# Two attention layers of a graph network: blocks of 625 edges in order, against windows of 32 destinations

**Profiler page.** How to read it: one execution, slowest core, us unless ns; L and a number is a source line. 1 busy time by engine, 2 the same in 40 slices (tenths; PEclk the granted TensorE clock), 3 DMA queues, 4 the chain that set the end, 5 groups by cost and what they waited for, 6 DMA issues and landing times. The chain is left out here.

```text
span 7682.6 us, 134719 instructions
## 1 busy us (share of the span) xinstructions
PE 5710.9 (74%) x34478; PEld 3951.1 (51%) x34478; DVE 4692.6 (61%) x9150; ACT 2129.5 (28%) x7963; POOL 4302.8 (56%) x3493
## 2 busy tenths in 40 slices
PE   1999599999999699999996877455555555555553
PEld 0887377777777455555555666233333333333332
DVE  2998366666666466666666831466556666666564
ACT  0444222222222244444441211222112222122121
POOL 1454244444444165555552410388888888888885
PEclk9999699999999755555556887577677777777776
DMA  2433333333333222121112355344343443344333
GB/s 58 148 142 150 81 85 84 83 84 85 85 85 84 34 38 37 37 37 36 37 35 76 117 234 210 97 65 65 63 64 65 65 64 63 64 64 65 62 65 49
DMA packets 553888, 606.87 MB, mean 79 GB/s; under 512 B 358102, under 2 KB 462378, under 8 KB 537709
## 3 DMA queue, kind: packets, MB, share of 16 engines
q0 software_dynamic: 214144, 221.98, 17.6%
q1 hardware_dynamic: 338491, 382.72, 15.8%
q10 hardware_dynamic: 1104, 0.36, 0.0%
HBM read 468.29 MB, written 136.84 MB: 79 GB/s over the span
## 5 line engine op out<-in xcount | busy, mean ns | idle before, releaser
L735 POOL DMA_INDIRECT gat_src_rows<-gat_rows,gat_idx x1650 | 1631.3, 989 | 1543.8 <-PE gat_ps_agg L807 964.4
L1332 POOL DMA_INDIRECT sums<-pairs_out,pairs_to_rows x825 | 1351.2, 1638 | 260.3 <-issue 230.8
L1488 DVE TENSOR_TENSOR pairs_prod<-pairs_ps_full,pairs_basis 125x512 f32<-125x512 f32 x825 | 566.0, 686 | 980.3 <-PE pairs_ps_full L1378 980.1
L1359 PE MATMUL pairs_ps_turn<-identb,pairs_src_rows 125*128 125x125 bf16 x1650 | 290.1, 270 | 1031.6 <-DMA pairs_src_rows<-pair_rows,pairs_idx 1031.6
L763 PE MATMUL gat_ps_e<-gat_pos,att 128*4 128x125 f32 (+1 forms) x4950 | 965.9, 310 | 73.1 <-ACT gat_pos L887 54.2
L1376 PE MATMUL pairs_ps_full<-w_stack,pairs_hid 128*125 128x512 bf16 x2475 | 971.0, 516 | 60.5 <-DVE pairs_prod L1488 60.1
L1321 POOL DMA_INDIRECT pairs_src_rows<-pair_rows,pairs_idx x825 | 838.3, 1016 | 254.3 <-issue 229.9
L1025 DVE TENSOR_TENSOR_SCAN gat_fore<-gat_reset,gat_carry,gat_logit 4x625 f32<-4x625 bf16 (+1 forms) x328 | 494.8, 1508 | 732.5 <-ACT gat_logit L875 591.1
L783 PE MATMUL gat_ps_m<-ident,gat_src_rows 125*128 125x125 f32 (+1 forms) x2475 | 749.9, 351 | 131.0 <-DVE gat_spread L955 80.6
L1409 ACT COPY pairs_hid<-pairs_ps_turn 128x250 bf16<-128x250 bf16 x825 | 305.4, 370 | 1640.8 <-PE pairs_ps_full L1378 1240.9
L1359 PEld LDWEIGHTS pairs_ps_turn<-identb,pairs_src_rows 125*128 125x128 bf16 x1650 | 206.6, 152 | 1055.5 <-issue 928.0
(11 more groups left out here) (268 smaller groups left out, 9746.3 us busy)
## 6 DMA issues: line engine op xcount, KB each, us to landing
gcn_share<-dense_ew SPq DMA_DIRECT2D x50, 1562.5 KB, 14.6
pairs_src_b<-in_src SPq DMA_DIRECT2D x165, 305.2 KB
dense_ew<-dense_full SPq DMA_DIRECT2D x25, 1562.5 KB, 5.2
dense_rel<-dense_full SPq DMA_DIRECT2D x25, 1562.5 KB, 8.7
soft_share<-dense_rel SPq DMA_DIRECT2D x25, 1562.5 KB, 6.5
gat_rel_b<-rel_row SPq DMA_DIRECT2D x330, 117.2 KB
gat_src_rows<-gat_rows,gat_idx POOLq DMA_INDIRECT x1650
pairs_rel_b<-rel_row SPq DMA_DIRECT2D x165, 117.2 KB
```

The source lines that it names most:

```text
L735: pool.indirect_dma_start(src_rows[:, s, j, :], None, ps_.rows, bass.IndirectOffsetOnAxis(ap=idx[:, s, j:j + 1], axis=0)).then_inc(gathere ...
L1332: pool.indirect_dma_start(core.sums[c], bass.IndirectOffsetOnAxis(ap=to_rows[:, s, j:j + 1], axis=0), out[:, c, :], None, bounds_check=NP ...
L1359: mm = pe.transpose(turn_ps[j % 2][:, h, 0:ET], src_rows[0:ET, s, j, h * P:(h + 1) * P], core.identb[0:ET, 0:ET])
L1488: v.tensor_tensor(prod[:, j % 2, :, 0:NBASIS], full[j % 2].rearrange("e (c b) -> e c b", b=NBASIS), basis[:, s, j, :].unsqueeze(1).to_broa ...
```

**Starting point.**

| | us |
|---|---|
| time, median of 3 runs (7672.11 to 7681.70) | 7673.72 |
| the profiled execution: its own time | 7684.45 |
| its span in the profile | 7682.6 |
| busy in the span: TensorE (PE) | 5710.9 |
| VectorE (DVE) | 4692.6 |
| GpSimd (POOL) | 4302.8 |
| ScalarE (ACT) | 2129.5 |

**Reference program.**

```python
def gatv2_layer(x, src, dst, Wl, Wr, att, bias, heads, out_ch):
    xl = (x @ Wl).reshape(N, heads, out_ch)
    xr = (x @ Wr).reshape(N, heads, out_ch)
    m = xl[src] + xr[dst]
    e = jnp.sum(jax.nn.leaky_relu(m, NEG_SLOPE) * att, -1)
    emax = jax.ops.segment_max(e, dst, num_segments=N)
    ee = jnp.exp(e - emax[dst])
    denom = jax.ops.segment_sum(ee, dst, num_segments=N)
    alpha = ee / denom[dst]
    out = jax.ops.segment_sum(alpha[..., None] * xl[src], dst, num_segments=N)
    return out.reshape(N, heads * out_ch) + bias
...
h = jnp.maximum(_layernorm(x, axis=-1), 0.0)
h = gatv2_layer(h, src, dst, Wl1, Wr1, att1, b1, heads=4, out_ch=64)
h = jax.nn.gelu(h, approximate=False)
x = x + gatv2_layer(h, src, dst, Wl2, Wr2, att2, b2, heads=1, out_ch=64)
```

**Modification.** Both passes go over windows of 32 destinations in place of blocks of edges. A new step, `edge_windows`, fetches for each of the 98 windows the 1152 edges (9 tiles of 128) from its first edge on; an edge of another destination gets a logit that weighs nothing. In `window_pass` the logits stand with one partition for each pair of head and node (128, or 32 for one head), the edges of the window along them, so that a maximum is a reduction along a partition. ScalarE and VectorE make the leaky ReLU. The weights are turned back tile by tile, and the sums of a window stay in PSUM over its nine tiles: the four heads write to four groups of 32 partitions, with a column of ones for the total. No accumulator, no scan and no fade is left. The ring of source rows has 3 windows. `finish_heads` and `finish_one` bring the sums to the layout that the next layer wants. The former passes stay as `edge_attention` for inputs that don't fit.

```diff
+GW = 32
+GTILES = 9
+GE = GTILES * P
+GWINS = -(-N // GW)
+GROUPS = 3
+GG = GTILES // GROUPS
+GC = GG * P
...
+def edge_windows(core):
+    with Stage(nc, "edges") as st:
...
+            @block.gpsimd
+            def _(pool):
+                for to, line in ((dsts, core.dst_line), (srcs, core.src_line)):
+                    pool.indirect_dma_start(to[:, :], None, line.rearrange("(e a) -> e a", a=1),
+                                            bass.IndirectOffsetOnAxis(ap=core.win_at[0:GWINS, WN + 1:WN + 2], axis=0)
+                                            ).then_inc(got, 16)
+            @block.vector
+            def _(v):
...
+                v.wait_ge(got, 32)
+                v.tensor_scalar(rel[:, :], dsts[:, 0:GE], core.win_node[0:GWINS, WN + 1:WN + 2], None, ALU.subtract
+                                ).then_inc(step, 1)
+                v.tensor_tensor(times[:, :], dsts[:, 0:GE], dsts[:, 1:GE + 1], ALU.not_equal).then_inc(step, 1)
+                v.tensor_copy(src_f[:, :], srcs[:, :]).then_inc(step, 1)
+                v.wait_ge(step, 2)
+                v.tensor_scalar(times[:, :], times[:, :], 1.0, None, ALU.add).then_inc(step, 1)
+                for t in range(GTILES):
+                    v.wait_ge(turned, 2 * t + 1)
+                    v.tensor_copy(core.win_src[:, :, t], turn[2 * t % 4]).then_inc(taken, 1)
+                    v.wait_ge(turned, 2 * t + 2)
+                    v.tensor_copy(core.win_times[:, :, t], turn[(2 * t + 1) % 4]).then_inc(taken, 1)
+            @block.tensor
+            def _(pe):
+                pe.wait_ge(step, 4)
+                for i in range(2 * GTILES):
+                    of, t = (src_f, times)[i % 2], i // 2
+                    if i >= 4:
+                        pe.wait_ge(taken, i - 3)
+                    pe.transpose(turn[i % 4], of[:, t * P:(t + 1) * P], core.ident[0:GWINS, 0:GWINS]).then_inc(turned, 1)
+            @block.sync
+            def _(sp):
+                sp.wait_ge(step, 1)
+                sp.dma_start(core.win_rel, rel[:, :]).then_inc(stored, 16)
+                sp.wait_ge(stored, 16)
+def window_pass(core, tag, H, rows, table, att, y):
+    nc = core.nc
+    JP = H * GW
+    CH = 2 if H == HEADS else 1
+    CW = P if H == HEADS else D
+    RW = rows.shape[1]
+    own = [slice(0, D + 1), slice(D + 1, 2 * D + 2), slice(2 * D + 1, 3 * D + 2), slice(3 * D + 2, 4 * D + 3)]
+    FW = table.shape[2]
+    RINGS = 3
+    with Stage(nc, tag) as st:
+        src_rows = st.sb("src_rows", [P, RINGS, GTILES, RW])
+        rel_b = st.sb("rel_b", [P, RINGS, GE], BF16)
+        spread = st.sb("spread", [P, RINGS, GE], BF16)
+        xr = st.sb("xr", [96, RINGS, FW], BF16)
+        pos = st.sb("pos", [CW, 2, CH, GC])
+        small = st.sb("small", [CW, 2, CH, GC])
+        logit = st.sb("logit", [JP, 2, GE])
+        low = st.sb("low", [JP, 2])
+        top = st.sb("top", [JP, 2, GROUPS])
+        back = st.sb("back", [P, 2, GG, JP])
+        inv = st.sb("inv", [JP, 2])
+        m_ps = [[st.bank(f"m{i}_{c}")[0:CW, 0:GC] for c in range(CH)] for i in range(2)]
+        e_ps = st.bank("e")[0:JP, 0:GC]
+        back_ps = [st.bank(f"back{i}")[:, 0:GG * JP] for i in range(2)]
+        out_bank = st.bank("out")
+        out_ps = [out_bank[0:JP, i * P:i * P + D + 2] for i in range(2)]
...
+        with nc.Block() as block:
+            @block.sync
+            def _(sp):
+                for w in range(GWINS):
+                    s = w % RINGS
+                    if w >= RINGS:
+                        sp.wait_ge(spread_done, w - RINGS + 1)
+                    sp.dma_start(rel_b[:, s, :], core.win_rel[w:w + 1, :].to_broadcast([P, GE])).then_inc(rows_in[s], 16)
+                    if w >= RINGS:
+                        sp.wait_ge(m_done, GROUPS * (w - RINGS + 1))
+                    sp.dma_start(xr[:, s, :], table.rearrange("n q c -> (n q) c")[w * 96:(w + 1) * 96, :]
+                                 ).then_inc(xr_in[s], 16)
+            @block.gpsimd
+            def _(pool):
+                for w in range(GWINS):
+                    s = w % RINGS
+                    if w >= RINGS:
+                        pool.wait_ge(summed, GROUPS * (w - RINGS + 1))
+                    for t in range(GTILES):
+                        pool.indirect_dma_start(src_rows[:, s, t, :], None, rows,
+                                                bass.IndirectOffsetOnAxis(ap=core.win_src[:, w, t:t + 1], axis=0)
+                                                ).then_inc(rows_got[s], 16)
+            @block.tensor
+            def _(pe):
+                def features(w, g):
+                    s, k = w % RINGS, w * GROUPS + g
+                    if g == 0:
+                        pe.wait_ge(rows_got[s], base[s] + (w // RINGS + 1) * 16 * GTILES)
+                        pe.wait_ge(xr_in[s], (w // RINGS + 1) * 16)
+                        pe.wait_ge(spread_done, w + 1)
+                    if k >= 2:
+                        pe.wait_ge(pos_done, k - 1)
+                    for c in range(CH):
+                        for i in range(GG):
+                            t = g * GG + i
+                            to = m_ps[k % 2][c][:, i * P:(i + 1) * P]
+                            pe.matmul(to, src_rows[:, s, t, 1 + c * (CW + 1):1 + c * (CW + 1) + CW], core.ident[:, :], start=True,
+                                      stop=False, is_transpose=True)
+                            mm = pe.matmul(to, xr[:, s, c * CW:(c + 1) * CW], spread[0:96, s, t * P:(t + 1) * P],
+                                           start=False, stop=True)
+                    mm.then_inc(m_done, 1)
+                def logits(w, g):
+                    s, k = w % RINGS, w * GROUPS + g
+                    pe.wait_ge(pos_done, k + 1)
+                    if k >= 1:
+                        pe.wait_ge(copied, k)
+                    for c in range(CH):
+                        pe.matmul(e_ps, att[:, c, :, :].rearrange("p h j -> p (h j)"), pos[:, k % 2, c, :], start=(c == 0),
+                                  stop=False)
+                    pe.matmul(e_ps, core.big_wide[96:P, 0:H, :].rearrange("p h j -> p (h j)"),
+                              spread[96:P, s, g * GC:(g + 1) * GC], start=False, stop=True).then_inc(e_done, 1)
+                def turn(w, g):
+                    k = w * GROUPS + g
+                    pe.wait_ge(raised, k + 1)
+                    if k >= 2:
+                        pe.wait_ge(taken, k - 1)
+                    for i in range(GG):
+                        mm = pe.transpose(back_ps[k % 2][:, i * JP:(i + 1) * JP],
+                                          logit[:, w % 2, (g * GG + i) * P:(g * GG + i + 1) * P], core.ident[0:JP, 0:JP])
+                    mm.then_inc(turned, 1)
+                def aggregate(w, g):
+                    s, k = w % RINGS, w * GROUPS + g
+                    pe.wait_ge(taken, k + 1)
+                    if k == 0:
+                        pe.wait_ge(cleared, 1)
+                    if g == 0 and w >= 1:
+                        pe.wait_ge(out_done, w)
+                    for i in range(GG):
+                        t = g * GG + i
+                        for h in range(H):
+                            mm = pe.matmul(out_ps[w % 2][h * GW:(h + 1) * GW, h % 2:h % 2 + D + 1],
+                                           back[:, k % 2, i, h * GW:(h + 1) * GW], src_rows[:, s, t, own[h]],
+                                           start=(t == 0), stop=(t == GTILES - 1))
+                    mm.then_inc(summed, 1)
+                for w in range(GWINS + 2):
+                    real, one, two = w < GWINS, 1 <= w <= GWINS, w >= 2
+                    if real:
+                        features(w, 0)
+                    if two:
+                        aggregate(w - 2, 2)
+                    if one:
+                        logits(w - 1, 2)
+                    if real:
+                        features(w, 1)
+                        logits(w, 0)
+                    if one:
+                        turn(w - 1, 0)
+                    if real:
+                        features(w, 2)
+                    if one:
+                        turn(w - 1, 1)
+                        aggregate(w - 1, 0)
+                    if real:
+                        logits(w, 1)
+                    if one:
+                        turn(w - 1, 2)
+                        aggregate(w - 1, 1)
+            @block.scalar
+            def _(act):
+                def shrink(w, g):
+                    k = w * GROUPS + g
+                    act.wait_ge(m_done, k + 1)
+                    if k >= 2:
+                        act.wait_ge(pos_done, k - 1)
+                    for c in range(CH):
+                        last = act.activation(small[:, k % 2, c, :], m_ps[k % 2][c], ACT.Copy, scale=SLOPE)
+                    last.then_inc(shrunk, 1)
+                def copy(w, g):
+                    k = w * GROUPS + g
+                    act.wait_ge(e_done, k + 1)
```

(243 more changed lines are left out.)

57 lines of the change are left out of this document (38 added, 19 removed).

**Outcome.** Run time went up by 0.9%.

The changed kernel takes 7748.0 us (median of 4 runs, 7736.5 to 7755.0) against 7676.1 us (median of 4 runs as well): 1.009 times the time before, 95% interval 1.0075 to 1.0105. The profiled execution has a span of 7753.2 us, 70.6 us more than the 7682.6 before.

| stretch | before | after | difference |
|---|---|---|---|
| start to the first gather of the four-head pass | 899.3 | 921.6 | +22.3 |
| from there to the first gather of the one-head pass | 1770.9 | 1668.3 | -102.6 |
| from there to the next layer (4076.7 and 4151.3) | 1406.5 | 1561.4 | +154.9 |
| from there to the end | 3605.9 | 3601.9 | -4.0 |

What follows compares the result with a forecast made beforehand. The prediction took the gathers' loop to bound each window: 48 us more for four heads, 86 for one, 20 for window edges, 154 in all. As some sums may overlap, it said 7800 us, range 7590 to 7960.

Steps and rivals of the forecast that it cites:

- The direction: Whole kernel: slower than before, chance 0.70; same 0.04, faster 0.26.
- the mechanism: Both passes: three-window ring makes gathers of window w wait for sums of w-3, so a window takes at least one loop.
- the last sums: End of the loop: 24 sums at 0.122 us, 2.9 us, with four heads; 0.5 to 0.8 us with one.
- a loop of nine gathers: Period of a window: gathers 10.95 us, then landing, features and sums; taken as 17.0 us (four heads), 14.8 (one).
- landing: In the loop: about 2.25 us from the end of the fifth gather to the first matmul on it.
- the first features: In the loop: six transpose-and-spread pairs at 0.22 us, 1.3 us, with four heads; about 0.5 to 1.0 us with one.
- Four heads: Four-head pass: 98 windows of 17.0 us are 1666 us, with fill 1690, against 1642 before: 48 us more.
- the narrower weights: Four-head loop: 17.7 us reckoned, less if these weights load faster, so 17.0 us taken.
- TensorE's own work: Four-head pass: TensorE's work in a window comes to about the same time as the loop.
- One head: One-head pass: loop of 14.5 to 15.3 us, 14.8 taken; 1450 us and 15 of fill, 86 us more.
- The edges of each window: Cutting out each window's edges, with its transposes: estimated at 20 us.
- The other side: Both passes: four-head sums side by side 1 us, landing 1.5; loops 15.2 and 13.9 us, about 7560 us; faster 0.26.

**Why the time rose by 72 us.**

The prediction was 7800 us, slower, and the kernel took 7748 us, slower by 72 us. The direction and the mechanism held. Two terms were off in opposite directions, the four-head pass forecast 129 us too high and the one-head pass 69 us too low, so that the total came within 52 us is in part luck. Measured between the first gathers, the one-head stretch grew by 155 us, the four-head stretch shrank by 103, and what stands ahead of both grew by 22.

1. *The main cause: a window's gathers wait for the last sums of three windows back.* The prediction said that this makes a loop of nine gathers, their landing, the first features and the last sums. In the changed kernel the parts add up to the period: 10.98 + 2.32 + 1.72 + 0.81 + 0.30 = 16.13 us with four heads, 10.93 + 1.66 + 1.81 + 0.84 + 0.27 = 15.51 us with one. Shown by a run: letting each third of the gathers wait for the same third of the sums, with the ring and the work unchanged, took 476 us away (7271.9 us, 0.9465 of the kernel before), and the periods fell to 11.9 and 14.6 us. Before the change, with five blocks in the ring, TensorE had the following windows (of the kernel before; stretch, its us, busy us and count of PE, PEld, DVE, ACT, POOL, PEclk, DMA, GB/s):

```profile
1000.00:2400.00 1400.00, 1382.25 (x12445) 1031.16 (x12443) 920.77 (x2376) 414.67 (x1259) 682.26 (x699) 1.00 0.33 84
2700.00:4000.00 1300.00, 1232.21 (x5749) 699.44 (x5748) 838.45 (x2020) 577.64 (x2175) 776.81 (x781) 0.50 0.20 37
```

With four heads it was busy in 1382 of 1400 us, so its own work and not the gathers' wait filled the period. With one head it was busy for 1232 of 1300 us, as in the changed kernel, and the rows don't say what set the period there. No run changed the depth of that ring.

2. *Four heads: forecast 48 us more in the pass, measured 81 us less* (1675 to 1594 us, from the first gather to the last sums). The term that was mis-sized is the last sums: 24 instructions at 0.122 us, 2.9 us, taken from matmuls with 128 columns of weights that wrote to all partitions. They took 0.81 us on the mean. Two things differ from the matmuls of that price: the weights have 32 columns, and the four heads write in turn to four groups of 32 partitions, so that neighbours overlap. The overlap is the smaller part: with the heads one after another the 24 instructions took 0.96 us at full clock in place of 0.55, which is still a third of 2.9, and TensorE was busy with them for 321 us in place of 187. That the rest comes from the narrower weights, as the prediction held possible, is likely but not shown. The order did not save the time by itself: with it undone the kernel took 7771.9 us, not to be told from 7748, as features and landing got shorter by nearly the same amount. What the prediction held for TensorE's own work, about as long as the loop, was wrong too. It was busy for 1141 of 1400 us, 13.1 of the 16.13 us of a window, and with the loop relaxed a window takes 11.9 us. Read from the busy times, this is why four heads gained: TensorE, full before, had 1.97 us of work for a tile and has 1.46 now, and the loop that took its place as the limit needs 16.13 us for nine tiles, 1.79 for one. Also, 33 us of the miss lie in the side of before: 825 tiles at 1.99 us make 1642 us, but the pass took 1675. And 22 us that the simpler finish and the next table gave were not forecast.

3. *One head: forecast 86 us more, measured 155.* The period was 15.51, not 14.8 us, and 98 times the difference are the 69 us that were missed. The term that was mis-sized is the first features: 1.81 us in place of 0.5 to 1.0, while landing was shorter, 1.66 in place of 2.25. The half clock is not the whole reason. The granted clock was 0.50 in this pass before the change too, and there a pair of transpose and spread took 0.37 us from one start to the next, so three take 1.1 us. In the changed kernel a pair takes 0.60 us at the same clock, three 1.8 us. Three rows of before, then three of after:

```profile
3303.27 0.47 PE L783 MATMUL gat_ps_m<-ident,gat_src_rows 125*65 125x125 f32 x1
3303.33 0.18 PEld L786 LDWEIGHTS gat_ps_m<-gat_spread,gat_windows 96*65 96x65 bf16 x1
3303.64 0.42 PE L783 MATMUL gat_ps_m<-ident,gat_src_rows 125*65 125x125 f32 x1
...
3311.74 0.42 PE L2339 MATMUL one_ps_m<-ident,one_src_rows 128*64 128x128 f32 x1 [0.63 <-DMA one_src_rows<-one_rows,win_src]
3312.09 0.13 PEld L2341 LDWEIGHTS one_ps_m<-one_spread,one_xr 96*64 96x64 bf16 x1 [0.22 <-issue]
3312.34 0.42 PE L2339 MATMUL one_ps_m<-ident,one_src_rows 128*64 128x128 f32 x1
```

Before, the weights of the spread (PEld) began to load 0.06 us after the transpose had begun; after, 0.35 us. The loads stood idle for 0.22 us ahead of each of the 882 spreads, for nothing that the profile shows. The weights have 64 columns in place of 65; whether that is the cause was not tried. As an estimate, three pairs at 0.37 us would have shortened the loop by 0.7 us, 68 us over the pass. The rest of the stretch is not the loop: 98 periods are 1520 of its 1561 us, the first and last windows 18, the finish 23 (12 before).

4. *How the 155 us split.* With the finer wait the one-head stretch is 1476 us, 85 less, and still 70 more than before: 59 in the pass and 11 in the finish. TensorE is busy there in all of 1200 us at half clock, 14.6 us a window: 98 times 14.6 is 1431 us, against 165 blocks at five tiles of 1.67 us, 1379. So 85 us are the loop. The rest is, as its busy time shows it, mostly TensorE's work over 882 tiles in place of 825, with the dearer pairs in it; no run took work off TensorE with the finer wait, so this part is argued. In the change as it was made this second limit lies hidden: taking the mask matmul out of the one-head pass took 103 us of 1300 off TensorE's busy time, and nothing off the kernel's time (7747.6 us).

5. *The edges of each window* were forecast at 20 us. The stretch ahead of the first gather grew by 22 us.

6. *The four-head part does not slow the one-head pass.* With the four-head pass changed and the one-head pass as before, the kernel took 7602.1 us (0.9887, interval 0.9871 to 0.9904), and its one-head stretch 1406.7 us against 1406.5. The four-head part as a whole, with the loop as it is, gains 80 us on the 7682 us that the kernel before took beside it; the one-head part then costs 146 us.

The other side, faster by some 120 us, was given as sums side by side and landing in 1.5 us. The sums did come out so, and the landing nearly so with one head (1.66 us). The time stayed above that of before because landing took 2.32 us and the features 1.72 us (1.3 forecast) with four heads, and because features and sums of the one-head pass took 2.65 us together, where that loop of 13.9 us left little more than 1 us for them.

**What to carry to other kernels.**

A ring's depth is counted from the consumer that lets go last. With three slots and sums that lag by two windows, gathers and the work on them took turns: with four heads GpSimd stood idle for 5 us of every 16, and TensorE was busy in only 1141 of 1400 us. Before adding slots, look at what one release covers: waiting by thirds of a window, at no memory, was worth 476 us of 7748. And price each term of the loop at the shape and the clock that it will have: sums priced from weights of 128 columns were forecast at 2.9 us and took 0.81, and a pair with weights of 64 columns took 0.60 us where one with 65 had taken 0.37 at the same clock.

**What the runs showed of the hardware.**

TensorE's granted clock went with its idle time in the four-head pass: 1.00 with 1382 us busy of 1400 before the change, 1.00 with 950 of 1000 after the wait was made finer, 0.87 with 1141 of 1400 in the changed kernel. There it stood idle for 3.5 us up to 1510.17 us, began the next features at full speed, and fell to half within them:

```profile
1510.39 0.28 PE L2339 MATMUL head_ps_m<-ident,head_src_rows 128*128 128x128 f32 x1
...
1511.18 0.42 PE L2339 MATMUL head_ps_m<-ident,head_src_rows 128*128 128x128 f32 x1
```

The Trainium skill, page "TensorE: Matmul & The Clock Gate", section "HAM oscillation — how this bites in real kernels", tells of a loop that waits for a transfer in each turn and so starts each turn at the lower clock. These rows agree with it in kind, though here the turn begins at the higher clock and drops soon after.

The one-head pass does not fit that: with the finer wait TensorE was busy in all 1200 us between 2400 and 3600 us, and the granted clock was 0.50 all the same. It was 0.50 in the one-head pass before the change as well, with 1232 us busy of 1300. Why is open; no run raised it.

A pair of an fp32 transpose and a bf16 spread took 0.37 us with 65 columns of weights and 0.60 us with 64, both at a granted clock of 0.50; with 64 the weight load of the spread came 0.35 us after the start of the transpose, with 65 it came 0.06 us after. The cause was not tried.

Matmuls with 32 columns of weights overlapped more when neighbours wrote to different groups of 32 partitions: 24 instructions took 0.55 us at full clock with the four groups in turn, 0.96 us with the neighbours mostly in the same group.
